# Three reorderings in a fused kernel of two layers: scores of grouped attention, a router's waits, a recurrence's weights

**Trace summary.** The page is one execution under the profiler, slowest core; times in us unless marked ns, Lnnn a source line. Parts: engine busy times, 40 slices in busy tenths (PEclk is TensorE's granted clock), DMA queues, the critical chain, the costliest instruction groups (busy, mean ns, idle before and its releaser), DMA issues.

```text
span 2114.8 us, 33769 instructions
## 1 busy us (share of the span) xinstructions
PE 1781.4 (84%) x10700; PEld 1519.5 (72%) x10700; DVE 1195.4 (57%) x2603; ACT 961.9 (45%) x2799; POOL 1101.8 (52%) x820
## 2 busy tenths in 40 slices
PE   3995899987968999997299993976999998459996
PEld 2895788877956777776288882755777777348886
DVE  5447788766465777776333336025677777623333
ACT  1352455542436777766033334053677776313332
POOL 7616554448145555643778722114556544486932
PEclk8998899987989999999599996987999999779998
DMA  7341000013320000010344422000000001234522
GB/s 225 98 141 48 13 26 11 22 28 115 121 66 13 26 13 12 18 40 21 112 162 147 165 61 62 0 1 13 21 13 13 25 5 40 66 129 135 181 69 75
DMA packets 111636, 134.97 MB, mean 64 GB/s; under 512 B 20113, under 2 KB 97425, under 8 KB 111249
## 3 DMA queue, kind: packets, MB, share of 16 engines
q1 hardware_dynamic: 86128, 98.35, 14.8%
q10 hardware_dynamic: 19232, 18.09, 2.6%
q0 software_dynamic: 6144, 16.79, 2.5%
HBM read 105.67 MB, written 27.53 MB: 63 GB/s over the span
## 4 chain that ended last, share of the span: by engine, by line
PE 57%; DVE 17%; ACT 13%; issue 6%; POOL 4%; DMA 1%; ACTq 1%; DVEq 0%; SPq 0%; POOLq 0%
PE psum L76 17%; PE psum L78 16%; PE psum L77 16%; ACT d2a_pr L1319 4%; ACT d1a_pr L1319 4%; PE psum L1562 2%; DVE d1a_pT_lo L1407 2%; POOL scattered L466 2%; DVE d2a_pT_lo L1407 2%; DVE x L492 1%; PE psum L1195 1%; DVE d2a_kT_lo L1363 1%; DVE d1a_kT_lo L1363 1%; ACT d2a_kT_hi L1291 1%; ACT d1a_kT_hi L1291 1%
## 5 line engine op out<-in xcount | busy, mean ns | idle before, releaser
L1070 POOL TENSOR_TENSOR d2a_pr<-d2a_pr,d2a_col 128x512 f32<-128x512 f32 x64 | 93.9, 1467 | 154.4 <-DVE d2a_col L1432 154.4
L1070 POOL TENSOR_TENSOR d1a_pr<-d1a_pr,d1a_col 128x512 f32<-128x512 f32 x64 | 93.9, 1466 | 154.4 <-DVE d1a_col L1432 154.4
L1319 ACT ACTIVATE d1a_pr<-psum,d1a_col 128x128 f32<-128x128 f32 (+1 forms) x256 | 104.1, 419 | 36.5 <-DVE d1a_col L1413 35.6
L1319 ACT ACTIVATE d2a_pr<-psum,d2a_col 128x128 f32<-128x128 f32 (+1 forms) x256 | 104.1, 419 | 36.5 <-DVE d2a_col L1413 35.6
L1667 DVE TENSOR_TENSOR d2m_hf<-psum,d2m_relu 128x512 f32<-128x512 f32 x46 | 31.8, 692 | 148.3 <-ACT d2m_relu L1613 148.3
L1667 DVE TENSOR_TENSOR d1m_hf<-psum,d1m_relu 128x512 f32<-128x512 f32 x46 | 31.8, 692 | 148.2 <-ACT d1m_relu L1613 148.2
L263 PE MATMUL psum<-ident,xn 128*128 128x128 f32 x128 | 32.0, 428 | 97.2 <-DVE xn L211 64.8
L1527 POOL TENSOR_TENSOR d2m_wts_lo<-raw,d2m_wts_hi 128x2048 fp32r<-128x2048 f32 x24 | 110.4, 4599 | 1.9
L1527 POOL TENSOR_TENSOR d1m_wts_lo<-raw,d1m_wts_hi 128x2048 fp32r<-128x2048 f32 x24 | 110.4, 4599 | 1.9
L1070 POOL TENSOR_TENSOR a_pr<-a_pr,a_col 128x512 f32<-128x512 f32 (+1 forms) x32 | 46.9, 1467 | 115.4 <-DVE a_col L1432 115.4
L263 PEld LDWEIGHTS psum<-ident,xn 128*128 128x128 f32 x128 | 23.3, 213 | 104.2 <-DVE xn L211 47.3
(11 more groups left out here) (551 smaller groups left out, 7224.5 us busy)
## 6 DMA issues: line engine op xcount, KB each, us to landing
raw<-in_L_ffn_w SPq DMA_DIRECT2D x48, 1024.0 KB
s_xg<-scattered SPq DMA_DIRECT2D x46, 128.0 KB, 2.3
mixed<-s_y SPq DMA_DIRECT2D x46, 128.0 KB, 1.7
raw<-in_L_ffn_wq SPq DMA_DIRECT2D x16, 256.0 KB, 3.0
raw<-in_L_ffn_wo SPq DMA_DIRECT2D x16, 256.0 KB, 2.7
d1m_xg<-scattered ACTq DMA_DIRECT2D x23, 128.0 KB, 2.1
mixed<-d1m_y ACTq DMA_DIRECT2D x23, 128.0 KB, 1.8
d2m_xg<-scattered ACTq DMA_DIRECT2D x23, 128.0 KB, 2.2
```

The costliest lines, as they stand in the source:

```text
L1070: gp.tensor_tensor(p, p, self.col[:, u % self.SLOTS, 3, :].unsqueeze(2).broadcast_to([P, HG, k]), ALU.mult).then_inc(self.p_ready, 1)
L1319: i = a.activation(self.pr[:, slot, h, 0:k], scores[:, h, :], ACT.Exp, scale=self.scale if self.rope else 1.0, bias=self.col[:, slot, 1, h ...
```

**Timings so far.**

- median of 3 runs: 2115.97 us (2113.43 to 2119.34)
- profiled execution: time, span: 2116.98 us, 2114.8 us
- TensorE (PE) busy: 1781.4 us, 84%
- VectorE (DVE) busy: 1195.4 us, 57%
- GpSimd (POOL) busy: 1101.8 us, 52%
- ScalarE (ACT) busy: 961.9 us, 45%
- chain that ended last: PE 57%, DVE 17%, ACT 13%, issue 6%, POOL 4%

**Task.**

```python
s1, s2: probs = softmax(x @ Wr); C = top-2 weights
        out = sum_e C[:, e] * (silu(x@Wg[e]) * (x@Wu[e])) @ Wd[e]              # 8 experts, 176 wide
            + sigmoid(x @ Wsg) * (silu(x@Sg) * (x@Su)) @ Sd                    # shared expert, 704 wide
a0:     rope attention, 16 heads of 128, window of 128 keys
d1, d2: attention: 32 query heads and 8 key heads of 64, causal; softmax(q @ k.T / 8) @ v @ wo
        then mixture of 8 experts: (relu(t @ w1) * (t @ w3)) @ w2, top 2, 1024 wide
rg:     h = silu(x @ w1.T + b1); h = conv(h, 4 taps, dilation 2)
        r, i = sigmoid(h @ wa.T + ba), sigmoid(h @ wx.T + bx)
        log_a = -8 * r * softplus(lam); a = exp(log_a)
        state = a * state + sqrt(1 - exp(2 * log_a)) * i * h; out = state @ w2.T + b2
```

**Change tried.**

- Attention of d1 and d2: the key's high and low parts are no longer stored twice with one half of 64 rows blank; the scores are 64-row matmuls on rows 0 to 63 and 64 to 127 in turns. They wait for all exps of the tile before. ScalarE does the exps ahead of the output's high part, VectorE the reciprocals (which wait for the exps) ahead of the output's low part.
- s1, s2: the router's work on VectorE has six gaps more, in which a unit of the shared expert is done; the router's banks move; GpSimd scatters after 4 expert pieces instead of 5; the results are added ahead of and behind the last shared unit.
- d1m, d2m: GpSimd adds the first of the two results, VectorE the second, and VectorE doesn't wait for the stores of padding steps.
- rg: the weights that are loaded ahead are split by GpSimd alone; the others are split between later steps; the soft plus stands behind the convolution.
- At the start ScalarE's blanking stores wait for x.

```diff
 Attention.tensor, scores
-            for b in range(2):
-                ge(pe, self.exp_ready, 2 * n + b - 1)
...
-                    product(nc, out[:, 2 * b:2 * b + 2, :], qkT[:, b, u * P:(u + 1) * P],
-                            self.kT[:, self.buffer(parity), :, keys], True, False)
+            if not self.rope:
+                ge(pe, self.exp_ready, 2 * n)
+                for m in range(2):
+                    for x, y, first in (("hi", "lo", True), ("lo", "hi", False), ("hi", "hi", False)):
+                        for b in range(2):
+                            rows = slice(b * self.d, (b + 1) * self.d)
+                            q = {"hi": self.qkT.hi, "lo": self.qkT.lo}[x][rows, self.buffer(parity), m, u * P:(u + 1) * P]
+                            key = {"hi": self.kT.hi, "lo": self.kT.lo}[y][rows, self.buffer(parity), keys]
+                            nc.tensor.matmul(out[:, 2 * b + m, :], q, key, start=first and m == 0, stop=False,
+                                             skip_group_check=True)
 Attention.scalar, group
+                if u < NT and not self.rope:
+                    exps(g, u)
                 if lagged(self.PV_LAG):
...
                         i = a.activation(self.oT.hi[to], src, ACT.Copy)
...
-                if u < NT:
+                if u < NT and self.rope:
                     exps(g, u)
 Attention.vector, group
+                if u < NT and not self.rope:
+                    dve.wait_ge(self.exp_ready, 2 * n + 2)
+                    v.reciprocal(self.col[:, slot, 3, :], self.col[:, slot, 2, :]).then_inc(self.inv_ready, 1)
                 if lagged(self.PV_LAG):
...
-                if u < NT:
+                if u < NT and self.rope:
                     dve.wait_ge(self.exp_ready, 2 * n + 2)
 SwigluMixture.tensor, shared
-                if counting and j == 0:
+                if counting and j == self.COUNT_AT:
                     self.router.count(pe)
-                    pe.wait_ge(*self.router.slots_ready(1))
 SwigluMixture.vector
+        def meanwhile():
+            j = begun[0]
+            hidden(self.units[0][j])
+            if j:
+                low(self.units[0][j - 1])
+            begun[0] += 1
+
+        self.router.vector(dve, self, meanwhile)
...
+        shared(late[:3])
+        dve.wait_ge(*self.router.share_ready(1))
+        self.add_results(dve, 0)
+        shared(late[3:])
+        for k in range(2):
+            dve.wait_ge(*self.y_stored[k](16 * ((STEPS + 1 - k) // 2)))
+        self.add_results(dve, 1)
 ReluMixture.gpsimd, behind the gather
+        g.tensor_tensor(back, back, self.router.share[:, 0, :].unsqueeze(2).broadcast_to([P, NT, C]),
+                        ALU.mult).then_inc(self.first_scaled.sem, 1)
+        pool.wait_ge(*self.first_scaled(1))
+        g.tensor_tensor(c.x[:, :, :], back, c.x[:, :, :], ALU.add).then_inc(self.added.sem, 1)
 ReluMixture.vector, end
-        self.add_results(dve)
+        self.add_results(dve, 1)
 GatedRecurrence.vector
-        self.split_low(dve, v, 1)
-        self.soft_plus(dve)
+        self.split_low(dve, slice(0, 1))
...
+        self.split_low(dve, slice(1, None))
...
+        self.soft_plus(dve)
```

More of the change, by code:

```diff
@@ L278 @@
 class Router:
-    LOGITS_BANK, COUNT_BANK = 4, 5
+    LOGITS_BANK, COUNT_BANK = 6, 7
     PITCH = 16
@@ L345, in scalar, with vector @@
         s.activation(self.ex[:, :, :], self.lg[:, :, :], ACT.Exp).then_inc(self.exp_ready.sem, 1)
-    def vector(self, dve, owner, meanwhile=None):
+    def vector(self, dve, owner, meanwhile=lambda: None):
         c, v = self.core, self.core.nc.vector
@@ L373, in vector @@
         settled(v.tensor_tensor(self.probs[:, :, :], self.ex[:, :, :], inv.unsqueeze(2).broadcast_to(wide), ALU.mult))
+        if self.shared:
+            dve.wait_ge(*self.gate_ready(1))
+        meanwhile()
         other = self.probs[:, :, :].unsqueeze(2).broadcast_to([P, NT, E, E])
@@ L385, in vector @@
             v.tensor_scalar(self.is_nth[:, j, :, :], self.lg[:, :, :], float(j), None, ALU.is_equal)
-        if meanwhile:
-            dve.wait_ge(*self.gate_ready(1))
-            meanwhile()
+        meanwhile()
         rank, counts = self.counts()
@@ L447, in set_up @@
         self.fetched = [t(f"fetched{j}", 16 * NT) for j in range(TOPK)]
-        self.added = t("added", TOPK * NT)
+        self.added = t("added", self.FIRST_ADDS + NT)
         self.xT_ready, self.xT_hi, self.xT_split = t("xT", STEPS), t("xT_hi", STEPS), t("xT_split", STEPS)
         self.y_ready = t("y", STEPS)
-        self.ready = self.added(TOPK * NT)
     def after(self, pool, tally, value, high):
@@ L480, in gather, with add_results @@
                     bass.IndirectOffsetOnAxis(ap=self.router.slots[:, j, t:t + 1], axis=0)).then_inc(self.fetched[j].sem, 16)
-    def add_results(self, dve):
+    def add_results(self, dve, j):
         c, v = self.core, self.core.nc.vector
[L484 to L493, removed]
+        dve.wait_ge(*self.fetched[j](16 * NT))
+        for t in range(NT):
+            if j:
+                dve.wait_ge(*self.added(min(t + 1, self.FIRST_ADDS)))
+            v.scalar_tensor_tensor(c.x[:, t, :], self.back[j][:, t, :], self.router.share[:, j, t:t + 1],
+                                   c.x[:, t, :], ALU.mult, ALU.add).then_inc(self.added.sem, 1)
 class SwigluMixture(Dispatch):
@@ L506 @@
     XT_BANK, HT2_BANK, Y_BANK = 2, 4, 6
-    EARLY, LATE_TILES = 5, 2
+    EARLY, LATE_TILES = 4, 2
+    COUNT_AT = 3
     DEPTH = 4
     MARKS = 2
+    FIRST_ADDS = NT
     def __init__(self, core, name, w, norm, prev, scattered, mixed):
@@ L531, in __init__ @@
         self.down_done, self.taken = t("down", n), t("taken", NT // 2)
+        self.ready = self.taken(NT // 2)
         self.xg_ready = [t(f"xg{j}", 16 * len(range(j, STEPS, self.DEPTH))) for j in range(self.DEPTH)]
@@ L608, in gpsimd @@
         self.gather(pool)
+        for k in range(2):
+            pool.wait_ge(*self.y_stored[k](16 * ((STEPS + 1 - k) // 2)))
     def plan(self, v, settled, expert, last):
@@ L806, in shared @@
         def shared(units, done=0):
-            for j in range(len(units) + 1):
-                if done <= j < len(units):
+            for j in range(done, len(units) + 1):
+                if j < len(units):
                     hidden(units[j])
@@ L836, in vector @@
         early = (NT - self.LATE_TILES) // 2
-        self.router.vector(dve, self, lambda: hidden(self.units[0][0]))
-        shared(self.units[0], 1)
+        begun = [0]
+        def meanwhile():
+            j = begun[0]
+            hidden(self.units[0][j])
+            if j:
+                low(self.units[0][j - 1])
+            begun[0] += 1
+        self.router.vector(dve, self, meanwhile)
+        shared(self.units[0], begun[0])
         take(range(early), len(self.units[0]))
@@ L846, in vector @@
                 low2(s)
-        shared(self.units[1])
+        late = self.units[1]
+        shared(late[:3])
+        dve.wait_ge(*self.router.share_ready(1))
+        self.add_results(dve, 0)
+        shared(late[3:])
+        for k in range(2):
+            dve.wait_ge(*self.y_stored[k](16 * ((STEPS + 1 - k) // 2)))
+        self.add_results(dve, 1)
+        dve.wait_ge(*self.added(TOPK * NT))
         take(range(early, NT // 2), self.PAIRS * NT)
-        dve.wait_ge(*self.taken(NT // 2))
-        self.add_results(dve)
 class Attention:
@@ L895, in __init__ @@
             self.v_group = core.sb(name + "_v_group", [P, NT, d])
-            self.kT = core.split(name + "_kT", [P, self.buffers, 2, T])
+            self.kT = core.split(name + "_kT", [P, self.buffers, T])
         if rope:
@@ L912, in __init__ @@
             self.v_proj, self.v_rows_ready, self.v_taken = s("v_proj"), s("v_rows"), s("v_taken")
-            self.k_blank = s("k_blank")
             self.stage = nth
@@ L1102, in score_view @@
         return self.core.psum[:, self.S_BANK:self.S_BANK + 2, :].rearrange("p s (m k) -> p (s m) k", k=L)[:, :, 0:k]
-    def k_halves(self):
-        return [(slice(s * self.d, (s + 1) * self.d), s) for s in range(2)]
     def tensor(self, pe):
@@ L1167, in scores @@
             keys = slice((u - u % 2) * P, (u - u % 2) * P + k)
-            if not self.rope and u == 0 and self.opening(g):
-                pe.wait_ge(self.k_blank, self.stage + 1)
-            for b in range(2):
-                ge(pe, self.exp_ready, 2 * n + b - 1)
[L1172 to L1177, removed]
-                    product(nc, out[:, 2 * b:2 * b + 2, :], qkT[:, b, u * P:(u + 1) * P],
-                            self.kT[:, self.buffer(parity), :, keys], True, False)
-                    i = nc.tensor.matmul(out[:, 2 * b:2 * b + 2, k - P:k], c.ident16[:, :],
-                                         self.mask[:, L - P:L].unsqueeze(1).broadcast_to([P, 2, P]),
+            if not self.rope:
[8 more added lines that the diff above has]
+                                             skip_group_check=True)
+                for b in range(2):
```

(76 more changed lines are left out.)

**After the run.** Slower: a run takes 0.81% more time than it did.

The changed kernel takes 2133.65 us (median of 6 runs, 2133.12 to 2142.03) against 2118.25 us of the kernel before (6 runs): a ratio of 1.0081, 95% interval 1.0067 to 1.0094. It is slower by 15 us. The forecast was 2080 us, with a range of 2054 to 2105.

The account below looks back on a forecast made before the run. The prediction took the order of the work, not TensorE alone, to set the pace where the change acts. Gains of 74 us and a loss of 37 gave 2116 - 74 + 37 = 2079, say 2080 us, range 2054 to 2105.

Parts of the forecast that it names:

- the blank key halves: Decoder attention: no longer storing blank key halves was to save 3 us.
- The attention's loop: Decoder attention: VectorE waiting for exps, then the output high part, adds +0.6 us a period, some 62 periods, +37 us.
- The shared units in s1 and s2: SwiGLU mixtures: six units spread over the router start about 24 us earlier; 18 us gained per stage, plus 3.
- The end of d1m and the start of rg: After the first ReLU mixture: half the additions on GpSimd, VectorE ends near 1275.5 not 1292.8; first convolution some 22 us earlier.
- The end of the kernel: Final additions, after the last mixture: half of them on GpSimd was to save 10 us.
- 64-row matmuls that don't overlap: Decoder attention, rival: twelve matmuls in place of six make the period 11.7 us; 2125 us if early gains also halve; slower 0.07.
- the router's interleaved waits: SwiGLU mixtures, rival: these waits halve the early gains; together with non-overlapping 64-row matmuls 2125 us; slower 0.07.

**Why the prediction was wrong.**

The kernel became slower because of one part of the change, the new order in the decoder attentions: ScalarE's exps ahead of the output's high part, VectorE's reciprocals ahead of the output's low part. With this order alone put back in the changed kernel it took 2069.0 us in place of 2133.65; with this order alone made in the kernel before, that took 2191.5 in place of 2119.1. Its price is 65 us in the one and 72 in the other. In the traces of the changed kernel and of the one with the order put back it is 67.7 us for the two attentions. Against that, 64-row scores and single keys bring 26.8 us there, so these two stages are 41 us longer, and the rest of the change, 24 us shorter, doesn't cover that.

The forecast had 74 us of gains and 37 us of loss; measured, with the blank key halves counted in the attentions, they are 24 and 41. So the loss was nearly at its size, and what failed is the sum of the gains, most of all the gain in s1 and s2. Point by point:

- **The attention's loop: right.** The forecast was that VectorE would wait for the exps and then for the output high part before it could do the output low part, that two times 1.62 us enter the loop of VectorE and ScalarE and 2.63 leave it, +0.6 us for two tiles and +37 us in all. The period went from 10.40 to 11.08 us, and the two stages grew by 20.0 and 21.0 us. It was also right that cheaper scores can't shorten this loop: the scores do get cheaper (below), and the loop doesn't notice. With the old order they do count, 26.8 us together with the single keys.
- **The shared units in s1 and s2: the step that failed.** The forecast counted 18 us for each stage and 3 more in the first, since TensorE's return from 58.85 to some 35 us ends the shared units about that much earlier, and it took the scatter as the only other limit. The two stages brought 10 us together, 39 were forecast. TensorE did return at 37.44, the scatter did start at 55.74, and the early units were taken 17 us earlier. But the expert steps began only 8.0 us earlier in s1 (first low part of rows at 90.65, before at 98.65), and 5.1 us earlier in s2, counted from the start of the stage. The load of the scattered rows stands in SyncE's program behind the last weight load, which waits for a split that GpSimd does after the scatter, and the change put a second such split of 4.3 us there: the load was issued at 85.93, in the kernel before at 85.77. There it had been hidden behind the shared units. With the first four of those loads issued ahead of the last two weight loads, the first low part came at 82.39, and the two stages were 19.7 us shorter than before. So this queue accounts for about 10 of the missing 29 us; for the other 19 the cause stays open.
- **The end of d1m and the start of rg: half right.** 17 us were forecast from halving VectorE's additions and dropping the wait for a padding step's store, and 18.6 came. A further 5 us were forecast from the weight splits moved to GpSimd and to later, and rg became 4.9 us longer instead. The eight normalised rows took 15.61 us beside GpSimd's splits, and 2.68 us with the splits held back. The kernel before already had such a pair: a split of 128x960 on VectorE took 5.55 us beside a GpSimd addition, and the next of the same size 1.14 us. The forecast took the 5.55 us for the split's own cost. VectorE and GpSimd in the kernel before:

```profile
1303.08 5.55 DVE L1771 TENSOR_TENSOR rg_waT_lo<-rg_rest,rg_waT_hi 128x960 fp32r<-128x960 f32 x1
1308.55 1.14 DVE L1771 TENSOR_TENSOR rg_wxT_lo<-rg_rest,rg_wxT_hi 128x960 fp32r<-128x960 f32 x1
```

```profile
1302.52 5.09 POOL L1784 TENSOR_TENSOR x<-x,rg_b 128x2048 f32<-128x2048 f32 x1 [15.68 <-DVE xnT_lo L220]
```

- **The end of the kernel: missed.** 10 us were forecast from the same halving of the additions, and nothing came: d2m has 292.5 us, before 292.3. In this stage GpSimd's last gather issue ends 3.1 us after VectorE's last expert work, where in d1m it ends 7.0 us before it, so GpSimd's multiply and add are not hidden. The timelines of GpSimd and VectorE in the changed kernel, then of VectorE in the kernel before:

```profile
2115.36 3.62 POOL L1555 TENSOR_TENSOR xn<-xn,d2m_r_share 128x2048 f32<-128x2048 f32 x1
2119.06 4.49 POOL L1558 TENSOR_TENSOR x<-xn,x 128x2048 f32<-128x2048 f32 x1
```

```profile
2111.57 0.69 DVE L1702 TENSOR_TENSOR d2m_hT_lo<-psum,d2m_hT_hi 128x512 fp32r<-128x512 f32 x1 [2.87 <-ACT d2m_hT_hi L1651]
2123.65 3.26 DVE L494 SCALAR_TENSOR_TENSOR x<-hres,d2m_r_share,x 128x256 f32<-128x256 f32 x8 [11.39 <-POOL x L1558]
```

```profile
2103.44 3.25 DVE L492 SCALAR_TENSOR_TENSOR x<-xn,d2m_r_share,x 128x256 f32<-128x256 f32 x8 [7.76 <-DMA mixed<-d2m_y]
```

  VectorE is free at 2112.3 and waits 11.39 us, at the end for two GpSimd operations of 8.1 us. Before, it waited 7.76 us for a store and then did the first eight additions in 3.25, 11.0 in all. So what the dropped wait gives, GpSimd's slower multiply and add take.

The side effect that the forecast feared most, 64-row matmuls that don't overlap, didn't come. A half of the early gains or more did go, which it had named beside that, but for another reason than the router's interleaved waits: SyncE's order in part, and the rest open. What the forecast lacked was the second limit behind the waits that it took away: a queue's program order, work on GpSimd beside VectorE's, the place of the gather.

**What to carry to other kernels.**

Where two engines hand work to each other in a fixed order, write down the loop through both for one period and put an operation that nobody in the loop needs under the other engine's long one; moving the long one "ahead" can uncover the short ones, here 0.7 us in each period of two tiles against the kernel before and 1.2 against the changed kernel with the old order. Before counting a removed wait as a gain, look for the next issue of the stage in every queue, DMA queues too: one that ends just before the old wait did becomes the new one. And work given to GpSimd can be paid by VectorE when both work at the same time, so look at what VectorE does beside it.

**What the runs showed of the hardware.**

VectorE and GpSimd stop each other for about the length of an operation. Eight normalised rows, 2.68 us alone, took 15.61 us beside GpSimd operations of 1.53, 5.57 and 6.92 us; the longest of the eight took 7.33 us, where each takes 0.41 alone. Two low parts took 6.69 us together beside one of 7.52, and 0.69 each alone. GpSimd's own four splits hardly changed with what VectorE did: 1.25, 1.53, 5.57 and 6.92 us beside the rows, 1.25, 1.54, 5.53 and 7.52 when held back until the rows were done. The reverse shows at the end of s2 in the changed kernel, where the first additions now run beside the gather's issues and one issue takes 2.94 us in place of 0.95 (2.94 to 3.74 in the four traces with this order):

```profile
593.64 3.24 DVE L494 SCALAR_TENSOR_TENSOR x<-xn,s_r_share,x 128x256 f32<-128x256 f32 x8
```

```profile
594.76 2.94 POOL L484 DMA_INDIRECT hres<-mixed,s_r_slots  x1 [0.30 <-issue]
```

The Trainium skill, SBUF — State Buffer, section "Who interferes with whom", says that a VectorE instruction with two inputs in SBUF contends with a GpSimd instruction that reads SBUF. The two low parts, each of two inputs in SBUF, agree. Of `tensor_scalar`, the operation of the normalised rows, the Trainium skill says there that it contends in the faster modes that use both ports, and that the loser then blocks for the whole instruction. The rows were held up in just that way, but 0.41 us for 256 values is near what a VectorE addition of 256 values took in d1a (0.42 at 805.06 in the kernel before), so the traces don't show a faster mode at work.

64-row matmuls on the two halves of the rows do run side by side. At a granted clock of 1.00 in both kernels, a pair of them with 256 columns started every 0.12 us (805.25, 805.37, 805.49), as single 128-row matmuls of 256 columns do (803.46, 803.57, 803.69). The twelve of a 256-key tile took 805.94 - 805.03 = 0.91 us, the six of 512 columns before them 0.80 + 0.78, a factor of 1.7. For a 128-key tile it was 0.81 us (810.78 to 811.59) against 0.44 + 0.47, a factor of 1.1. The Trainium skill, TensorEngine Tiling (Array Packing), section "Theoretical Speedup", has up to 2 times for a contraction of at most 64 rows; the wide tile comes near it here, the narrow one doesn't.
